# Causal attention on one Trainium2 core: the mask of the transposed scores moves from TensorE to GpSimd, behind the exponential

## The chip, the cores and the metric

The kernel runs on 1 core of one Trainium2 chip. The metric is the time of one execution on the device in microseconds (us), where lower is better. The core's engines run beside each other and hand work over by semaphores: TensorE (PE; its weight loads are shown apart as PEld), VectorE (DVE), ScalarE (ACT), GpSimd (POOL) and SyncE (SP), which only starts DMAs here.

## The reference

Four layers, each an attention or convolution and a feed-forward part, run one after the other on x of 16 x 128 tokens of width 256. The change touches the attention of the last layer alone: causal softmax attention of 16 heads of width 16, where every sequence has 128 tokens, and the keys and the values are the same array, the context.

```python
x = x + tanh(g_xattn[3]) * _L3_xattn_ref(_layernorm(x), ctx, ctx)
...
def _L3_xattn_ref(query, key, value):          # B=16, S=128, 16 heads of 16
    ...
    scores = einsum('bhqd,bhkd->bhqk', q, kj) * SCALE
    causal = j0 + k_off > q_idx
    scores = where(causal, -inf, scores)
    chunk_max = scores.max(axis=-1)
    exp_c = exp(scores - new_m)
    new_s = exp_c.sum(axis=-1)
    out = einsum('bhqk,bhkd->bhqd', exp_c / new_s, vj)
```

## The kernel before, in words

`causal_attention` works on 16 tiles t, one sequence of 128 tokens each. All order is written out by hand: each engine has its own list of instructions, and semaphores say how far the others have come. The stretch lies near the end of the program, between the quantised feed-forward part and `ternary_ffn`.

**For each tile.** GpSimd makes stacks in float16 (high and low parts of a float32): `qs` from the normalised queries, `ks` from the context `cx`, and it copies the values to `vx` with a column of ones. TensorE turns the stacks (`TQ` holds the turned queries, then the turned keys; `T2` the queries with the shift), and ScalarE and VectorE copy them out of PSUM to `qT`, `kT` and `qT2`. The scores are made twice. `scores(t, r)` makes `S1` for half r of the heads (8 heads), query by key, and VectorE takes the maximum of each row from it (`maxima`). The negative maximum goes back into the query stack (`negated`), the stack is turned again, and `shifted_scores(t, r)` makes `ST`, key by query, already shifted by the maximum. ScalarE takes the exponential of `ST` to `E` (`exponentials(t, r)`), and `values(t, r)` multiplies `E` by `vx` into `O`. VectorE copies `O` to `oT` (`evacuate`), TensorE turns it back to `B`, and VectorE divides by the sum (`inv`, `on`) and adds to `X` (`output`).

**The mask.** `masked` puts two matmuls of 512 columns ahead of the eight products of each half: the identity times a table of zeros and a large negative number (`LOW`). Side 0 of the table is for `S1`, side 1 for `ST`.

**What runs beside it.** VectorE also prepares the weights of the next stage for `ternary_ffn`, a piece in each of the tiles 1 to 12, behind `evacuate(t)`: a reduction and small instructions (tiles 1 and 9), four `tensor_scalar` of 256 columns (tiles 2, 3 and 5 to 8; tile 2 has three small ones more), or one or two wide ones (tiles 4 and 10 to 12).

**Order.** TensorE runs three tiles ahead with the turned stacks and two with `S1`. In tile t its list is: `shifted_scores(t,0)`, `turned_back(t-1)`, `shifted_turned(t+1)`, `queries_turned(t+3)`, `scores(t+2,0)`, `shifted_scores(t,1)`, `keys_turned(t+3)`, `values(t,0)`, `scores(t+2,1)`, `values(t,1)`. GpSimd makes the stacks of tile after tile; `vx` has four buffers, so the copy of tile t waits for `values(t-4,1)`.

In the rows the PSUM tiles `S1` and `T2` appear as `ca_S` and `ca_T`, `qT` and `qT2` both as `ca_qT`.

Of the kernel before, what the change touches and what calls it, by code (L numbers as in the profile page):

```python
# [14 lines left out]
P = 128  # L15
# [2895 lines left out]
def causal_attention(nc, sh, a, gate, next_weights):  # L2911
# [13 lines left out]
    AHEAD, SHIFTED = 3, 2  # L2925
    Q = 4
    with ExitStack() as ctx:
# [3 lines left out]
        def sem(n):  # L2931
# [3 lines left out]
        maskf = sb("maskf", [P, 2, HALF, P])  # L2935
        mask = sb("mask", [P, 2, HALF, P], BF16)
# [5 lines left out]
        qs = sb("qs", [P, 4, NH, SLOT], F16)  # L2942
        ks = sb("ks", [P, 2, NH, SLOT], F16)
        vx = sb("vx", [P, 4, NH, CW])
# [16 lines left out]
         s_S1, s_max, s_neg, s_ST, s_E, s_O, s_oT, s_B, s_inv, s_on, s_res) = map(sem, (  # L2961
             "set", "mask", "mask16", "stats", "mv", "std", "rstd", "shift", "norm", "qhi", "qlo", "khi", "klo", "vx", "TQ", "TK", "T2", "qT", "kT",
             "q2", "S1", "max", "neg", "ST", "E", "O", "oT", "B", "inv", "on", "res"))
# [6 lines left out]
        with nc.Block() as block:  # L2970
# [8 lines left out]
            def _(pool):  # L2979
                nc.gpsimd.memset(maskf[:, :, :, :], 0.0).then_inc(s_set, 1)  # L2980
# [5 lines left out]
                nc.gpsimd.affine_select(out=maskf[:, 0, :, :], in_=maskf[:, 0, :, :], compare_op=ALU.is_ge, fill=LOW,  # L2986
                                        base=0, pattern=[[0, HALF], [-1, P]], channel_multiplier=1).then_inc(s_mask, 1)
# [5 lines left out]
                for t in range(NB):  # L2993
                    q = sh.H[:, t, :].rearrange("p (h d) -> p h d", d=HD)
                    k = cx[:, t, :].rearrange("p (h d) -> p h d", d=HD)
                    pool.wait_ge(s_norm, t + 1)
                    if t >= 4:
                        pool.wait_ge(s_T2, t - 3)
                    for slot in (0, 1):
                        last = nc.gpsimd.tensor_copy(qs[:, t % 4, :, slot * HD:(slot + 1) * HD], q)  # L3000
                    last.then_inc(s_qhi, 1)
                    pool.wait_ge(s_qhi, t + 1)
                    nc.gpsimd.tensor_tensor(qs[:, t % 4, :, 2 * HD:3 * HD], q, qs[:, t % 4, :, 0:HD], ALU.subtract).then_inc(s_qlo, 1)
# [9 lines left out]
                    if t >= 4:  # L3013
                        pool.wait_ge(s_O, 2 * (t - 3))
                    nc.gpsimd.tensor_copy(vx[:, t % 4, :, 0:HD], k).then_inc(s_vx, 1)

            @block.scalar
            def _(act):
# [31 lines left out]
                act.wait_ge(s_mask, 2)  # L3050
                nc.scalar.activation(mask[:, :, :, :], maskf[:, :, :, :], ACT.Copy).then_inc(s_mask16, 1)
                normalise(4)
                for t in range(AHEAD):
                    queries(t)
                shifted_queries(0)
                for t in range(NB):
# [6 lines left out]
                    if t + 5 < NB:  # L3063
                        normalise(t + 5)

            @block.vector
            def _(dve):
# [19 lines left out]
                def negated(t):  # L3087
                    dve.wait_ge(s_max, 2 * t + 2)
                    nc.vector.tensor_scalar(qs[:, t % 4, :, PARTS], m[:, t % 2, :], -1.0, None, ALU.mult).then_inc(s_neg, 1)
# [67 lines left out]
            def _(pe):  # L3157
# [5 lines left out]
                def queries_turned(t):  # L3163
                    pe.wait_ge(s_qlo, t + 1)
                    if t:
                        pe.wait_ge(s_kT, t)
                    turn(TQ, qs[:, t % 4, :, :], s_TQ)
# [6 lines left out]
                def shifted_turned(t):  # L3174
# [3 lines left out]
                    turn(T2, qs[:, t % 4, :, :], s_T2)  # L3178

                def masked(out, side, r, rows_used, left, right, done):  # L3180
                    for j in range(2):
                        nc.tensor.matmul(out[:, j, :, :], sh.ident16[:, :], mask[:, side, :, :], start=True, stop=False, skip_group_check=True)
                    for i in range(HALF):
                        for j in range(2):
                            rows = slice(j * SLOT, j * SLOT + rows_used)
                            last = nc.tensor.matmul(out[:, j, i, :], left[rows, r * HALF + i, :], right[rows, r * HALF + i, :],
                                                    start=False, stop=True, skip_group_check=True)
                    last.then_inc(done, 1)

                def scores(t, r):  # L3190
# [5 lines left out]
                    masked(S1, 0, r, PARTS, qT[:, t % 2, :, :], kT[:, t % 4, :, :], s_S1)  # L3196

                def shifted_scores(t, r):
# [4 lines left out]
                    masked(ST, 1, r, PARTS + 1, kT[:, t % 4, :, :], qT2[:, t % 2, :, :], s_ST)  # L3203
# [406 lines left out]
```

## Time and profile before

| what | value |
|---|---|
| median of 3 runs | 2369.03 us (2364.43 to 2369.61) |
| time of the profiled execution | 2351.08 us |
| span of the profiled execution | 2348.4 us |
| stretch of causal attention | 2092.4 to 2242.1 us of the span |
| tiles 0 to 15, from copy to copy of `O` | 2132.10 to 2239.42 us |

The profile is of one execution, and times in it are counted from the start of its span; the time of that execution is 2.7 us longer than the span. In the rows the first two numbers of the timeline are the start and the length in us, xN counts the instructions that a row merges, and the bracket at the end says how long the engine had been idle and who released it.

### The profile page before, as it was taken

The numbers are of one execution on the slowest core, as the hardware profiler recorded it, in microseconds if no ns is written. First come the engines' busy times: TensorE is split into PE (matmuls) and PEld (weight loads), VectorE is DVE, ScalarE is ACT, GpSimd is POOL, SyncE is SP. The second block draws the span as 40 slices with busy tenths as digits, with TensorE's granted clock in tenths as the row PEclk, the third lists the DMA queues.
The fourth block names the chain that finished last, engine by engine and source line by source line (L and its number), as shares of the span: only waits on it lengthen the run. The fifth ranks groups of instructions, "written<-read, shape, count | busy, mean of one in ns | idle before, by whom it ended". The sixth has DMA issues, their size and how long they took to land. (4 is left out here: it accounts for less than half of the span.)

```text
span 2348.4 us, 48779 instructions
## 1 busy us (share of the span) xinstructions
PE 1907.5 (81%) x17593; PEld 1089.6 (46%) x17617; DVE 1671.2 (71%) x2792; ACT 1339.2 (57%) x1808; POOL 866.7 (37%) x730
## 2 busy tenths in 40 slices
PE   3776999999997886899996768888888887658856
PEld 1343656556564564478873432232332323434533
DVE  4776755555555557843346989999999998557875
ACT  3454633333335675643333459999999998445565
POOL 4750000000001460600034437777777778233301
PEclk9887999999997997999998765555555555778988
DMA  7343112212113105312323016666666667010100
GB/s 207 91 174 122 69 65 67 67 67 67 65 68 125 48 3 223 132 42 65 70 70 117 1 36 113 113 111 112 112 113 112 110 113 113 1 72 2 24 17 27
DMA packets 384866, 195.29 MB, mean 83 GB/s; under 512 B 312301, under 2 KB 355311, under 8 KB 382703
## 3 DMA queue, kind: packets, MB, share of 16 engines
q1 hardware_dynamic: 381617, 184.47, 32.8%
q0 software_dynamic: 3072, 8.39, 1.1%
q8 instruction: 119, 1.95, 0.4%
q14 instruction: 58, 0.48, 0.1%
HBM read 94.99 MB, written 23.09 MB: 50 GB/s over the span
## 5 line engine op out<-in xcount | busy, mean ns | idle before, releaser
L2435 POOL CAST qa_pT<-qa_eT 128x2048 bf16<-128x2048 uint8 x256 | 477.6, 1893 | 143.8 <-PE qa_O L2455 127.8
L2501 ACT ACTIVATE qa_e<-qa_scores,qa_nb 128x2048 uint8<-128x2048 f32 x256 | 510.4, 1994 | 4.4
L2445 PE MATMUL qa_S<-qa_kT,qa_qT 32*128 32x512 f16 x1024 | 373.2, 615 | 117.6 <-DVE qa_scores L2512 116.2
L2512 DVE TENSOR_SCALAR_CACHE_REDUCE qa_scores<-qa_S,qa_sq 128x1024 f32<-128x1024 f32 (+1 forms) x256 | 453.4, 1804 | 4.3 <-PE qa_S L2445 3.4
L2445 PEld LDWEIGHTS qa_S<-qa_kT,qa_qT 32*128 32x128 f16 x1024 | 64.7, 108 | 325.7 <-DVE qa_scores L2512 287.9
L1116 POOL MEMSET rms_nothing<- 128x512 f16 x1 | 0.5, 524 | 580.0 <-POOLq L3500 580.0
L973 PE MATMUL moe_G<-hT,moe_W 128*128 (+1 forms) x792 | 193.7, 381 | 7.1 <-DVE moe_zero L941 7.1
L982 PE MATMUL moe_O<-moe_W,moe_ap 128*128 (+1 forms) x1584 | 194.5, 273 | 4.1 <-DVE moe_ap L937 4.1
L913 ACT ACTIVATE moe_ap<-moe_a 128x512 f16<-128x512 f32 x132 | 83.1, 629 | 194.8 <-DVE moe_a L935 194.8
L973 PE MATMUL moe_U<-hT,moe_W 128*128 (+1 forms) x792 | 192.7, 380 | 0.0
L982 PEld LDWEIGHTS moe_O<-moe_W,moe_ap 128*128 128x128 f16 x1584 | 154.4, 98 | 50.6 <-DVE moe_ap L937 3.9
L932 DVE TENSOR_TENSOR moe_t<-moe_sg,moe_wb 128x512 f32<-128x512 f32 x132 | 91.3, 692 | 112.1 <-ACT moe_sg L908 107.6
L2455 PEld LDWEIGHTS qa_O<-qa_V,qa_pT 128*128 128x128 bf16 x4096 | 119.2, 104 | 111.7 <-POOL qa_pT L2435 108.3
L2512 DVE TENSOR_SCALAR_CACHE_REDUCE qa_scores<-qa_S,qa_sq,qa_first_mx 128x1024 f32<-128x1024 f32 x128 | 170.4, 1331 | 0.0
L937 DVE TENSOR_TENSOR moe_ap<-moe_a,moe_ap 128x512 f16<-128x512 f32 x132 | 91.4, 692 | 91.8 <-ACT moe_ap L913 91.8
L908 ACT ACTIVATE moe_sg<-moe_G 128x512 f32<-128x512 f32 x132 | 78.8, 597 | 131.2 <-PE moe_G L973 131.0
L2455 PE MATMUL qa_O<-qa_V,qa_pT 128*128 128x16 bf16 x4096 | 131.1, 175 | 7.6 <-POOL qa_pT L2435 7.6
L1779 PE MATMUL moe_GU<-moe_xs,moe_W 128*128 128x256 f16 x1104 | 130.6, 276 | 3.9 <-issue 3.9
L1704 DVE TENSOR_TENSOR moe_a<-moe_GU,moe_sg 128x512 f32<-128x512 f32 x78 | 53.9, 691 | 104.2 <-PE moe_GU L1779 88.7
L973 PEld LDWEIGHTS moe_U<-hT,moe_W 128*128 (+1 forms) x792 | 77.6, 98 | 94.0 <-issue 0.8
L1588 ACT ACTIVATE moe_ap<-moe_a 128x512 f16<-128x512 f32 x78 | 49.2, 630 | 119.7 <-DVE moe_a L1704 119.7
L1779 PEld LDWEIGHTS moe_GU<-moe_xs,moe_W 128*128 x1104 | 109.0, 99 | 17.9 <-issue 4.2
(438 smaller groups left out, 3377.3 us busy)
## 6 DMA issues: line engine op xcount, KB each, us to landing
moe_wb<-weights_T SPq DMA_DIRECT2D x264, 128.0 KB, 2.8
moe_W<-in_moe_w SPq DMA_DIRECT2D x40, 384.0 KB, 11.8
moe_W<-in_moe_w SPq DMA_DIRECT2D x11, 1152.0 KB, 15.7
moe_xs_rows<-rms_nothing SPq DMA_DIRECT2D x46, 128.0 KB, 1.9
moe_ys_rows<-moe_ys SPq DMA_DIRECT2D x23, 256.0 KB, 2.1
conv_rows<-conv_parts SPq DMA_DIRECT2D x16, 256.0 KB, 3.2
qa_eT<-qa_e SPq DMA_TRANSPOSE x256, 3.1
conv_qst<-conv_rows SPq DMA_DIRECT2D x96, 32.0 KB
```

The costliest lines, as they stand in the source:

```text
L908: nc.scalar.activation(sg[:, u, :], G[:, u, :], ACT.Silu).then_inc(s_sg[u], 1)
L913: nc.scalar.activation(ap[:, u, 0, :], a[:, u, :], ACT.Copy).then_inc(s_hi[u], 1)
L932: nc.vector.tensor_tensor(t1[:, u, :], sg[:, u, :], wb[:, u, :], ALU.mult).then_inc(s_t1[u], 1)
L937: nc.vector.tensor_tensor(ap[:, u, 1, :], a[:, u, :], ap[:, u, 0, :], ALU.subtract).then_inc(s_lo[u], 1)
L973: last = nc.tensor.matmul(X_[:, u, :], sh.W[:, f, wp, base + k * P:base + (k + 1) * P], sh.hT[:, xp, k, bass.ds(c * CT, CT)], start=i == 0 ...
L982: last = nc.tensor.matmul(O[:, t, :], ap[:, u, xp, t * P:(t + 1) * P], sh.W[:, f, wp, 4 * P:TW], start=False, stop=False, skip_group_check ...
L1779: last = nc.tensor.matmul(out[:, half * SLOT_TILE:(half + 1) * SLOT_TILE], W[:, bass.ds(f, 1), wp, base + k * P:base + (k + 1) * P], xs[:, ...
L2435: nc.gpsimd.tensor_copy(pT[:, u % RING, :, :].rearrange("p (b r) q -> p b r q", r=2), pairs).then_inc(s_cast, 1)
L2445: last = nc.tensor.matmul(S[:, banks[i], :], qT[rows, g, t * P:(t + 1) * P], kT[rows, g, parts[i] * QW:(parts[i] + 1) * QW], start=True, s ...
L2455: last = nc.tensor.matmul(O[:, h * HD:(h + 1) * HD], pT[:, u % RING, b, :], V[:, b, h * HD:(h + 1) * HD], start=b == 0, stop=b == NB - 1)
L2501: nc.scalar.activation(e8[:, u % RING, :], scores[:, u % RING, :], ACT.Exp, bias=nb[:, p % 2, i:i + 1], accum_out=sums[:, u:u + 1]).then_i ...
L2512: nc.vector.tensor_scalar(target, S[:, banks[0]:banks[-1] + 1, :], sq[:, t, h:h + 1], so_far, ALU.mult, ALU.max, accum_out=greatest).then_ ...
```

## The change

GpSimd no longer builds the mask's second side, and `ST` is made without the two mask matmuls: its eight products open the accumulation themselves. Behind each exponential a new instruction on GpSimd, `affine_select` over the 128 x 1024 float32 values of `E`, writes zero where the key is later than the query, in place; `values(t, r)` waits for it (`s_cut`) where it waited for the exponential (`s_E`). The query stack gets five buffers instead of four and the values six, the stacks of four tiles are made up front, and GpSimd makes those of tile t+4 between and behind the two cuts of tile t. ScalarE normalises a tile one step earlier. The mask of `S1` stays.

```diff
+    QUERIES, VALUES = 5, 6
...
-        mask = sb("mask", [P, 2, HALF, P], BF16)
+        mask = sb("mask", [P, HALF, P], BF16)
...
-        qs = sb("qs", [P, 4, NH, SLOT], F16)
+        qs = sb("qs", [P, QUERIES, NH, SLOT], F16)
...
-        vx = sb("vx", [P, 4, NH, CW])
+        vx = sb("vx", [P, VALUES, NH, CW])
...
-                nc.gpsimd.affine_select(out=maskf[:, 1, :, :], in_=maskf[:, 1, :, :], compare_op=ALU.is_ge, fill=LOW,
-                                        base=0, pattern=[[0, HALF], [1, P]], channel_multiplier=-1).then_inc(s_mask, 1)
...
+                def value_stack(t):
+                    if t >= VALUES:
+                        pool.wait_ge(s_O, 2 * (t - VALUES + 1))
+                    nc.gpsimd.tensor_copy(vx[:, t % VALUES, :, 0:HD], cx[:, t, :].rearrange("p (h d) -> p h d", d=HD)).then_inc(s_vx, 1)
+
+                def later_keys_cut(t, r):
+                    pool.wait_ge(s_E, 2 * t + r + 1)
+                    e = E[:, r, :, :, :].rearrange("p j i q -> p (j i) q")
+                    nc.gpsimd.affine_select(out=e, in_=e, compare_op=ALU.is_ge, fill=0.0,
+                                            base=0, pattern=[[0, NG], [1, P]], channel_multiplier=-1).then_inc(s_cut, 1)
+
+                for t in range(AHEAD + 1):
+                    query_stack(t)
+                    key_stack(t)
+                    value_stack(t)
+                for t in range(NB):
+                    later_keys_cut(t, 0)
+                    if t + AHEAD + 1 < NB:
+                        query_stack(t + AHEAD + 1)
+                    later_keys_cut(t, 1)
+                    if t + AHEAD + 1 < NB:
+                        key_stack(t + AHEAD + 1)
+                        value_stack(t + AHEAD + 1)
...
                 normalise(4)
+                normalise(5)
...
-                    masked(ST, 1, r, PARTS + 1, kT[:, t % 4, :, :], qT2[:, t % 2, :, :], s_ST)
+                    products(ST, r, PARTS + 1, kT[:, t % 4, :, :], qT2[:, t % 2, :, :], True, s_ST)
...
-                    pe.wait_ge(s_E, 2 * t + r + 1)
+                    pe.wait_ge(s_cut, 2 * t + r + 1)
```

On GpSimd, in the middle of the stretch, the list before has one tile's stacks behind the other: `ca_vx` of one tile, then two casts and a subtraction for the queries and the same for the keys.

```order
L3015 COPY ca_vx<-ca_cx 128x16x16
L3000 CAST ca_qs<-H 128x16x16
L3000 CAST ca_qs<-H 128x16x16
L3003 TENSOR_TENSOR ca_qs<-H,ca_qs 128x16x16
L3009 CAST ca_ks<-ca_cx 128x16x16
L3009 CAST ca_ks<-ca_cx 128x16x16
L3012 TENSOR_TENSOR ca_ks<-ca_cx,ca_ks 128x16x16
```

The changed list has at the same place the two cuts of `E`, the first ahead of the query stack and the second ahead of the key stack and the values.

```order
L3023 AFFINE_SELECT ca_E<-ca_E 128x1024
L2998 CAST ca_qs<-H 128x16x16
L2998 CAST ca_qs<-H 128x16x16
L3001 TENSOR_TENSOR ca_qs<-H,ca_qs 128x16x16
L3023 AFFINE_SELECT ca_E<-ca_E 128x1024
L3010 CAST ca_ks<-ca_cx 128x16x16
L3010 CAST ca_ks<-ca_cx 128x16x16
L3013 TENSOR_TENSOR ca_ks<-ca_cx,ca_ks 128x16x16
L3018 COPY ca_vx<-ca_cx 128x16x16
```

The stacks are the same seven instructions, now split in two by a cut, and each part stands behind a wait for an exponential.

On TensorE one tile before goes as follows, from the second half of `ST` to the `B` of the same tile.

```order
L3182 MATMUL ca_ST<-ca_mask,ident 128x512 x2
L3186 MATMUL ca_ST<-ca_qT,ca_kT 128x128 x8
L3160 MATMUL ca_TQ<-identh,ca_ks 128x128 x8
L3215 MATMUL ca_O<-ca_E,ca_vx 32x128 x8
L3182 MATMUL ca_S<-ca_mask,ident 128x512 x2
L3186 MATMUL ca_S<-ca_kT,ca_qT 128x128 x8
L3215 MATMUL ca_O<-ca_E,ca_vx 32x128 x8
L3182 MATMUL ca_ST<-ca_mask,ident 128x512 x2
L3186 MATMUL ca_ST<-ca_qT,ca_kT 128x128 x8
L3224 MATMUL ca_B<-ident,ca_oT 128x128 x4
```

The same place of the changed list:

```order
L3207 MATMUL ca_ST<-ca_qT,ca_kT 128x128 x8
L3183 MATMUL ca_TQ<-identh,ca_ks 128x128 x8
L3238 MATMUL ca_O<-ca_E,ca_vx 32x128 x8
L3218 MATMUL ca_S<-ca_mask,ident 128x512 x2
L3207 MATMUL ca_S<-ca_kT,ca_qT 128x128 x8
L3238 MATMUL ca_O<-ca_E,ca_vx 32x128 x8
L3207 MATMUL ca_ST<-ca_qT,ca_kT 128x128 x8
L3247 MATMUL ca_B<-ident,ca_oT 128x128 x4
```

The two pairs of mask matmuls ahead of `ST` are gone, and nothing else has changed its place on this engine.

## Rows read from the trace of the kernel before

**Rows 1.** Busy time by engine from copy to copy of `O`, tiles 0 and 5.

```profile
core 0: us, PE busy (x) PEld busy (x) DVE busy (x) ACT busy (x) POOL busy (x), PEclk, DMA share, GB/s
2132.10:2139.49 7.39, 6.50 (x101) 3.93 (x100) 5.24 (x9) 4.47 (x5) 3.10 (x9) 1.00 0.01 2
...
2170.85:2178.34 7.49, 6.53 (x100) 3.93 (x100) 6.95 (x14) 4.47 (x5) 3.24 (x9) 1.00 0.01 3
```

**Rows 2.** Timeline of one tile: from the copy of `O` of tile 5 to tile 6's.

```profile
2170.47 0.75 POOL L3000 CAST ca_qs<-H 128x256 f16<-128x256 f32 x2
...
2170.85 0.68 DVE L3101 COPY ca_oT<-ca_O 128x512 f32<-128x512 f32 x1
2170.95 1.02 ACT L3043 ACTIVATE ca_E<-ca_ST 128x1024 f32<-128x1024 f32 x1 [2.02 <-PE ca_ST L3186]
...
2171.45 2.23 DVE L2887 TENSOR_SCALAR tf_n<-tf_f,tf_h 128x256 f16<-128x256 f32 x4
...
2171.59 0.66 PE L3224 MATMUL ca_B<-ident,ca_oT 128*128 128x128 f32 x4 [0.68 <-DVE ca_oT L3101]
...
2173.64 1.02 ACT L3031 ACTIVATE ca_qT<-ca_TQ 128x1024 f16<-128x1024 f16 x1
...
2173.83 0.60 PE L3182 MATMUL ca_ST<-ca_mask,ident 128*128 128x512 bf16 x2
...
2174.80 1.02 ACT L3043 ACTIVATE ca_E<-ca_ST 128x1024 f32<-128x1024 f32 x1
2174.81 0.61 PE L3160 MATMUL ca_TQ<-identh,ca_ks 128*128 128x128 f16 x8
...
2176.02 0.60 PE L3182 MATMUL ca_S<-ca_mask,ident 128*128 128x512 bf16 x2
...
2176.88 0.64 PE L3215 MATMUL ca_O<-ca_E,ca_vx 128*32 128x128 f32 x16
2176.99 1.22 DVE L3085 TENSOR_REDUCE ca_m<-ca_S 128x8 f32<-128x1024 f32 x1 [0.44 <-PE ca_S L3186]
...
2178.34 0.69 DVE L3101 COPY ca_oT<-ca_O 128x512 f32<-128x512 f32 x1
```

**Rows 3.** Waits of TensorE, 2132 to 2224 us: total, times, longest.

```profile
PE ca_B L3224 <- DVE ca_oT L3101: 8.2, 12, 0.7
```

**Rows 4.** Timeline of the set-up on GpSimd, with VectorE and the first matmuls.

```profile
2092.40 0.96 POOL L2980 MEMSET ca_maskf<- 128x1024 f32 x1 [69.93 <-POOLq L3500]
...
2098.49 1.81 POOL L2983 MEMSET ca_vx<- 128x2048 f32 x1
...
2100.45 0.64 POOL L2986 TENSOR_SCALAR_AFFINE_SELECT ca_maskf<-ca_maskf 128x512 f32<-128x512 f32 x1 [0.16 <-POOL ca_vx L2983]
2100.51 0.60 DVE L3079 SCALAR_TENSOR_TENSOR ca_shift<-ca_mv,ca_rstd 128x4 f32<-128x4 f32 x1
...
2103.44 1.01 PE L3160 MATMUL ca_TQ<-identh,ca_qs 128*128 128x128 f16 x8 [13.45 <-POOL ca_qs L3003]
```

**Rows 5.** Timeline: `tensor_scalar` beside GpSimd (tile 4), and alone.

```profile
2163.90 0.67 POOL L3003 TENSOR_TENSOR ca_qs<-H,ca_qs 128x256 f16<-128x256 f32 x1
2164.05 1.61 DVE L2883 TENSOR_SCALAR tf_f<-tf_f 128x2048 f32<-128x2048 f32 x1
...
2087.65 0.43 DVE L2782 TENSOR_SCALAR qf_hq<-qf_z 128x512 f16<-128x512 f32 x1
...
2216.88 1.22 DVE L2905 TENSOR_SCALAR tf_f<-tf_f 128x2048 f32<-128x2048 f32 x1
```

**Rows 6.** Timeline of the first half of `ST` of tile 0.

```profile
2123.26 1.28 ACT L3043 ACT_TABLE_LOAD   x1
...
2123.30 1.04 PE L3182 MATMUL ca_ST<-ca_mask,ident 128*128 128x512 bf16 x2 [1.12 <-ACT ca_qT L3037]
...
2124.92 1.02 ACT L3043 ACTIVATE ca_E<-ca_ST 128x1024 f32<-128x1024 f32 x1 [0.37 <-PE ca_ST L3186]
```

**Rows 7.** Timeline of the end: the second `O` of tiles 14 and 15.

```profile
2234.02 0.64 PE L3215 MATMUL ca_O<-ca_E,ca_vx 128*32 128x128 f32 x16 [0.69 <-ACT ca_E L3043]
...
2238.71 0.65 PE L3215 MATMUL ca_O<-ca_E,ca_vx 128*32 128x128 f32 x16 [0.54 <-ACT ca_E L3043]
```

More of the change, by code:

```diff
@@ L2934, in causal_attention @@
         cx = sb("cx", [P, NB, D])
-        maskf = sb("maskf", [P, 2, HALF, P])
-        mask = sb("mask", [P, 2, HALF, P], BF16)
+        maskf = sb("maskf", [P, HALF, P])
+        mask = sb("mask", [P, HALF, P], BF16)
         stats = sb("stats", [P, NB, 6])
@@ L2979, in _ @@
             def _(pool):
-                nc.gpsimd.memset(maskf[:, :, :, :], 0.0).then_inc(s_set, 1)
+                nc.gpsimd.memset(maskf[:, :, :], 0.0).then_inc(s_set, 1)
                 nc.gpsimd.memset(qs[:, :, :, :], 0.0).then_inc(s_set, 1)
@@ L3049, in _ @@
                         normalise(2 * c + 1)
-                act.wait_ge(s_mask, 2)
-                nc.scalar.activation(mask[:, :, :, :], maskf[:, :, :, :], ACT.Copy).then_inc(s_mask16, 1)
+                act.wait_ge(s_mask, 1)
+                nc.scalar.activation(mask[:, :, :], maskf[:, :, :], ACT.Copy).then_inc(s_mask16, 1)
                 normalise(4)
+                normalise(5)
                 for t in range(AHEAD):
@@ L3062, in _ @@
                     exponentials(t, 1)
-                    if t + 5 < NB:
-                        normalise(t + 5)
+                    if t + 6 < NB:
+                        normalise(t + 6)
             @block.vector
@@ L3088, in negated @@
                     dve.wait_ge(s_max, 2 * t + 2)
-                    nc.vector.tensor_scalar(qs[:, t % 4, :, PARTS], m[:, t % 2, :], -1.0, None, ALU.mult).then_inc(s_neg, 1)
+                    nc.vector.tensor_scalar(qs[:, t % QUERIES, :, PARTS], m[:, t % 2, :], -1.0, None, ALU.mult).then_inc(s_neg, 1)
                 def keys(t):
@@ L3177, in shifted_turned, with products @@
                         pe.wait_ge(s_q2, t)
[L3178 to L3182, printed above, removed]
+                    turn(T2, qs[:, t % QUERIES, :, :], s_T2)
+                def products(out, r, rows_used, left, right, opens, done):
                     for i in range(HALF):
@@ L3186, in masked @@
                             last = nc.tensor.matmul(out[:, j, i, :], left[rows, r * HALF + i, :], right[rows, r * HALF + i, :],
-                                                    start=False, stop=True, skip_group_check=True)
+                                                    start=opens, stop=True, skip_group_check=True)
                     last.then_inc(done, 1)
@@ L3195, in scores @@
                         pe.wait_ge(s_max, 2 * t + r)
-                    masked(S1, 0, r, PARTS, qT[:, t % 2, :, :], kT[:, t % 4, :, :], s_S1)
+                    for j in range(2):
+                        nc.tensor.matmul(S1[:, j, :, :], sh.ident16[:, :], mask[:, :, :], start=True, stop=False, skip_group_check=True)
+                    products(S1, r, PARTS, qT[:, t % 2, :, :], kT[:, t % 4, :, :], False, s_S1)
                 def shifted_scores(t, r):
@@ L3214, in values @@
                             h = 2 * (r * HALF + i) + j
-                            last = nc.tensor.matmul(O[c * CW:(c + 1) * CW, r * 2 + pair, :], vx[:, t % 4, h, :], E[:, r, j, i, :],
+                            last = nc.tensor.matmul(O[c * CW:(c + 1) * CW, r * 2 + pair, :], vx[:, t % VALUES, h, :], E[:, r, j, i, :],
                                                     start=True, stop=True, skip_group_check=True)
```

24 lines of the change are left out of this document (11 added, 13 removed).

## The prediction

> **What bounds the kernel now.** I read the busy times by tile first, then the timeline of one tile, then who waits for whom. A tile takes 7.39 to 7.49 us [rows 1]. TensorE looks like the bound: it is busy for 6.5 us of it at the full clock, and the change takes four matmuls of 512 columns a tile from it. But the second tile of these rows does the same TensorE work in 0.1 us more, while VectorE's busy time rises from 5.24 to 6.95 us. So two loops of nearly equal length set the pace, and the reader should see that the masks of `ST` lie on neither.
>
> The first loop goes through three engines. `oT` of tile 5 is copied from 2170.85 to 2171.53, and only then may TensorE start `B` at 2171.59, after 0.68 us of idle time [rows 2]; this wait comes in 12 tiles of the middle, 8.2 us in all [rows 3]. Behind `B` come the turned stacks, which ScalarE copies out; its copy of the queries ends at 2173.64 + 1.02 = 2174.66, and the turned keys, which want the same PSUM tile, start at 2174.81. Then follow `O`, the second half of `S1` at 2176.02, its maximum on VectorE at 2176.99, and the next `oT` at 2178.34 [rows 2]. The first `ST` half of a tile stands ahead of `B`, inside the idle 0.68 us; the second, with its mask at 2173.83, lies beside ScalarE's copy. Without weight work (tile 0) this loop takes 7.39 us.
>
> The second loop is VectorE's own list: in tile 5 it is busy for 6.95 us and waits 0.44 us for the second half of `S1` [rows 1, 2], which wants the first maximum and still has its mask. The weight piece is in this loop: four instructions in 2.23 us from 2171.45 [rows 2].
>
> **The change, part by part.** *The masks of ST, removed.* A pair costs TensorE 0.60 us from first to last, about 0.54 from start to start, 1.04 us at the lower clock [rows 2, 6]. In the steady tiles it is hidden twice, by the wait for `oT` and by ScalarE's copy, so I take 0 for 15 tiles, where simple addition would take off 2 x 0.54 x 16 = 17 us.
>
> *The cut, added 32 times.* The trace has the same operation on 512 values, 0.64 us [rows 4]. Twice that is 1.28; the fixed part, 2 x 0.96 - 1.81 = 0.11 from the two fills of 1024 and 2048 values [rows 4], comes once, so 1.17. I take 1.2. A hand-over between engines adds about 0.1 (0.06 from `oT` to `B`, 0.15 from ScalarE to the turned keys [rows 2]).
>
> *Does O wait for it?* The first half: `E` of tile 6 ends at 2171.97 [rows 2], its cut would end at some 2173.3, and that `O` is due only after 2175.3, behind the turned keys. Slack 2 us. The second half is tight. `E` follows ScalarE's copy, which ends at 2174.66, and no longer waits for the longer `ST`: it can start at 2174.6 instead of 2174.80 and end at 2175.6. The cut then runs from 2175.7 to 2176.9, and `O` is ready at 2177.0 instead of 2176.88, 0.15 us late [rows 2]. Queued behind this wait is `ST` of the next tile, which has become 0.54 us shorter. The one who waits for `O` is `oT` at 2178.34: `O` would end at 2177.65, so 0.6 us of cover is left. If the cut took over 1.8 us, it would be on the path with all that is above.
>
> *GpSimd's own list.* Two cuts (2.4) and the stacks (3.24 [rows 1], including its blocked time) make 5.6 of 7.4 us. The stacks are made a tile earlier than they are wanted, and the deeper buffers take their waits away, so no one waits for a stack: 0.
>
> *VectorE beside GpSimd.* This is where a price can hide. In tile 4 a `tensor_scalar` of 2048 values starts at 2164.05 while GpSimd subtracts until 2163.90 + 0.67 = 2164.57, and takes 1.61 us; alone it takes 1.22 [rows 5]. At 2100.51 an instruction on four values takes 0.60 us, until just after GpSimd's `affine_select` ends [rows 4]. So some VectorE instructions stand still while GpSimd works. The Trainium skill says so too (SBUF — State Buffer, "Who interferes with whom"): the two share a pair of ports, and an instruction in a two-port mode, or with two inputs from SBUF, holds it or waits for it as a whole. This trace agrees, with 1.61 against 1.22 us. Read alone, that rule speaks against a change that gives GpSimd 2.4 us more per tile beside a VectorE that is nearly full.
>
> By the rows: four instructions of 256 values would take about 0.3 us each alone (0.43 for 512 and 1.22 for 2048 [rows 5], so about 0.52 us per 1000 values and 0.16 fixed), about 1.0 together with their overlap. They take 2.23, since they alternate with the subtraction, two casts and the next subtraction. After the change, beside the same piece stands the cut of the next tile's first half. `E` of that half starts at about 2170.65, so the cut asks at 2171.75, behind the first and during the second of the four. The third then waits for 1.2 us, the fourth for one cast (0.75 / 2 [rows 2]): the piece ends about 2.25 us after its start, as before. I take +0.06 for each of tiles 3 and 5 to 8. With the cut one place earlier it is +0.3 each. With nobody in the way the piece would shrink to 1.0, but then the first loop holds the tile at 7.39: -0.1 each.
>
> The other pieces: in tiles 1 and 9 a reduction is followed by small instructions, which then fall on the query subtraction, 0 to 0.65 each (0.67 [rows 5]); I take 0.3, as I see no such instruction beside GpSimd. In tile 2 three small ones follow the four, one of them with two inputs like the one that waited at 2100.51 [rows 4]: 0.6 (-0.9 to 0.8). Tile 10 has two of 1024 values and waits for a cut of 1.2 in place of a subtraction of 0.67: 0.5. In tile 12 `output` meets a cut: 0.3 at most, taken. Sum: 0.3 + 0.6 + 0.6 + 0.5 + 0.3 = **+2.3** (-1.4 to +4.7).
>
> *The start.* GpSimd's set-up releases the first matmul at 2103.44 without a pause [rows 4]. Fills: `maskf` half as long (-0.43), `qs` and `vx` 1024 values longer each (+0.83 each, by 1.81 - 0.96 = 0.85 per 1024), one `affine_select` less (-0.64): +0.6. Then TensorE saves the first `ST` mask at the lower clock, 0.97. But ScalarE's table load, 2123.26 + 1.28 = 2124.54, holds the first exponential: it started at 2124.92 [rows 6], so only 0.38 is to be had there, and the way over ScalarE gets 0.2 longer; the way over TensorE, which ends in the wait of VectorE for its third tile, gets 0.4 shorter. I take **-0.4** (-1.0 if the set-up is hidden, +1.2 if the clock rises a few groups of matmuls later).
>
> *The end.* In tiles 14 and 15 nothing covers the cut: both second `O` already wait for `E`, 0.69 and 0.54 us [rows 7]. Each comes 1.3 later, 2.6 in all; between them two pairs of masks go from the path, 1.1. **+1.5** (1.2 to 1.9).
>
> The sum is 2.3 - 0.4 + 1.5 = +3.4 us, so the profiled execution of 2351.1 us would become 2354.5. The median before is 18 us above that execution, and the change adds to it the same: 2369.0 + 3.4 = **2372.4 us**. About 0.2% (4.7 us) is what a measurement can tell from no change here.
>
> **The rivals.**
>
> *A, the cut in front of VectorE.* The same lock, on the wrong side: if `E` of the next first half is done before the second of the four instructions starts, the cut stands ahead of three of them, +0.3 in five tiles; the small instructions take their full waits (0.65 in tiles 1 and 9, 0.8 in tile 2), tile 10 pays 0.85 because `output` then meets the query subtraction, tile 12 its 0.3. That is 4.7, with the end and the start +5.8, 2375. It decides from a cut that asks before 2171.7 in the time of [rows 2]. For it: the cut asks within 0.1 us of that. Against: the alternation in [rows 2] never held VectorE for more than one GpSimd instruction at a time.
>
> *B, TensorE was the bound after all.* If the 1.08 us of masks per tile were on the path, the stretch would shorten by up to 17 us, 2352. For it: TensorE is busy for 6.5 of 7.4 us. Against: the two waits above, each longer than what the mask leaves.
>
> *C, the clock falls.* All masks are full-size matmuls, and TensorE would be busy for about 5.4 of 7.4 us at the full clock. The granted clock was 1.00 in both tiles, 2.4 GHz [rows 1]. At 1.2 GHz the pair of masks takes 1.04 instead of 0.60 us [rows 2, 6], a factor of 1.7; 5.4 us become 9.3, and a tile takes at least 2 us longer: 13 tiles, +25 us or more, 2395. The Trainium skill (TensorE: Matmul & The Clock Gate, "What's actually happening") says that the default is the lower clock and that activity releases it, so that less work could cost more time; no run here shows where it turns.
>
> **How the numbers follow.** The forecast gets 0.58, rival A 0.30, rival B 0.08, rival C 0.04. The bounds of the terms reach from -1.4 - 1.0 + 1.2 = -1.2 to 4.7 + 1.2 + 1.9 = +7.8. The three runs before lie between 4.6 us below and 0.6 above their median, so I give 4 below and 3 above: 2364 to 2380, which takes in A and leaves out B and C. Slower by over 0.2% needs +4.7: A, C and nothing of the forecast, 0.34; faster is B and a little of the scatter, 0.09; the rest, 0.57, is no change.
>
> **What would show it.** `affine_select` on `E` takes 1.1 to 1.3 us, 32 times. The wait of `B` for `oT` grows by about 0.3 a tile, and TensorE's busy time in a tile falls to some 5.4 us while the tile stays at 7.4 to 7.5. The second `O` of tiles 14 and 15 comes 1.3 us behind `E`. The pieces of four instructions keep 2.1 to 2.6 us. I am wrong if the tiles fall below 7.3 us (then `ST` was on the path), if `oT` waits for `O` (the cut is longer than I think), or if `tensor_scalar` pieces last 3 us.

## The result: slower by 0.33%, and the profile after

The changed kernel takes 2377.03 us (median of 20 runs, 2370.75 to 2387.03) where the kernel before takes 2370.30 (20 runs, 2364.43 to 2377.32). The ratio is 1.0033, 95% interval 1.0021 to 1.0044: 7.8 us more (5.0 to 10.4; the two medians alone differ by 6.7), where +3.4 was forecast; the median lies inside the range, 4.6 us above the forecast.

In the profiled execution (2374.57 us, span 2372.8) the stretch from GpSimd's first fill to the copy of `O` of tile 15 takes 153.9 us, where it took 147.0. The two profiled executions are 23.5 us apart; nearly all of what is not in this stretch lies ahead of it, in parts of the program that the change does not touch. The parts of the stretch: up to the first copy 39.59 instead of 39.70; tiles 0 to 12 102.60 instead of 98.05 (+4.55); from the copy of tile 13 to that of tile 15 11.68 instead of 9.27 (+2.41). Busy time by engine from copy to copy in the kernel after, tiles 0, 4, 5, 6 and 14, with the columns of [rows 1] (PEclk is the mean granted clock, 1.00 for 2.4 GHz):

```profile
2148.77:2156.38 7.61, 5.44 (x95) 3.71 (x96) 5.29 (x9) 4.36 (x6) 5.44 (x10) 1.00 0.01 2
...
2180.78:2189.28 8.50, 6.93 (x95) 4.83 (x96) 6.32 (x11) 4.35 (x6) 6.15 (x10) 0.80 0.01 2
2189.28:2196.89 7.61, 5.51 (x95) 3.71 (x96) 7.07 (x13) 4.60 (x6) 5.69 (x11) 1.00 0.00 1
2196.89:2204.89 8.00, 5.51 (x95) 3.71 (x96) 7.46 (x13) 4.24 (x6) 5.42 (x10) 1.00 0.01 3
...
2257.22:2263.05 5.83, 4.32 (x52) 2.54 (x50) 1.86 (x4) 2.05 (x2) 2.18 (x2) 0.50 0.01 3
```

TensorE lost 1.0 us of work a tile, as meant (5.51 for 6.53 in tile 5), and the tile got longer. In tile 4 the granted clock is 0.80: part of that tile ran at 1.2 GHz, and the same matmuls were busy for 6.93 us. Tiles 7 and 10 read 0.80 too (8.49 and 8.35 us), the last one 0.50; before, every tile reads 1.00. Such a stretch below 1.00 is called a fall from here on.

GpSimd's cuts, then two waits of TensorE from 2148 to 2241 us, tiles 0 to 11 (total, times, longest), in the kernel after:

```profile
L3023 POOL TENSOR_SCALAR_AFFINE_SELECT ca_E<-ca_E x32: 1091/1091/2111, 2143.2 to 2260.8; 128x1024 f32<-128x1024 f32 x32
```
```profile
PE ca_B L3247 <- DVE ca_oT L3124: 14.9, 12, 1.4
...
PE ca_O L3238 <- POOL ca_E L3023: 0.5, 2, 0.2
```

The first row gives the shortest, median and longest cut in ns: it takes 1.09 us where nothing stands in its way. The wait of `B` for the copy of `O` went from 0.68 to 1.24 us a tile [rows 3]: the removed mask turned into waiting. `O` hardly waits for a cut in these tiles.

VectorE, GpSimd and `B` behind the copy of `O` of tile 4 and around those of tiles 5 and 6, kernel after:

```profile
2181.39 1.22 DVE L2883 TENSOR_SCALAR tf_f<-tf_f 128x2048 f32<-128x2048 f32 x1
2181.44 2.11 POOL L3023 TENSOR_SCALAR_AFFINE_SELECT ca_E<-ca_E 128x1024 f32<-128x1024 f32 x1 [0.60 <-ACT ca_E L3065]
2181.52 1.01 PE L3247 MATMUL ca_B<-ident,ca_oT 128*128 128x128 f32 x4 [1.22 <-DVE ca_oT L3124]
...
2188.66 0.67 POOL L3013 TENSOR_TENSOR ca_ks<-ca_cx,ca_ks 128x256 f16<-128x256 f32 x1
2189.00 0.40 DVE L3112 TENSOR_SCALAR ca_qs<-ca_m 128x16 f16<-128x16 f32 x1
...
2190.01 0.66 PE L3247 MATMUL ca_B<-ident,ca_oT 128*128 128x128 f32 x4 [1.09 <-DVE ca_oT L3124]
...
2196.69 0.32 DVE L3112 TENSOR_SCALAR ca_qs<-ca_m 128x16 f16<-128x16 f32 x1
2196.89 0.68 DVE L3124 COPY ca_oT<-ca_O 128x512 f32<-128x512 f32 x1
2197.43 1.09 POOL L3023 TENSOR_SCALAR_AFFINE_SELECT ca_E<-ca_E 128x1024 f32<-128x1024 f32 x1 [0.48 <-ACT ca_E L3065]
2197.49 2.74 DVE L2887 TENSOR_SCALAR tf_n<-tf_f,tf_h 128x256 f16<-128x256 f32 x4
```

And `negated` of the same place in the kernel before:

```profile
2170.76 0.20 DVE L3089 TENSOR_SCALAR ca_qs<-ca_m 128x16 f16<-128x16 f32 x1
```

`negated`, 16 values a row, takes 0.40 us beside the subtraction of the keys, where it took 0.20 in the kernel before, there beside two casts [rows 2]; it stands ahead of the copy of `O` in VectorE's list. In tile 6 the cut starts 0.06 ahead of the four instructions, and they take 2.74 us instead of 2.23 [rows 2]: rival A's case. The slow matmuls of tile 4 begin with `B`, behind its wait of 1.22 us (0.68 before [rows 2]), and so they do in tiles 7 and 10; but in tile 5 `B` waits 1.09 us and runs at the full clock.

The end, second `O` of tile 14 and both of tile 15, kernel after:

```profile
2254.16 1.02 ACT L3065 ACTIVATE ca_E<-ca_ST 128x1024 f32<-128x1024 f32 x1
2255.25 1.09 POOL L3023 TENSOR_SCALAR_AFFINE_SELECT ca_E<-ca_E 128x1024 f32<-128x1024 f32 x1 [2.13 <-ACT ca_E L3065]
2256.40 0.78 PE L3238 MATMUL ca_O<-ca_E,ca_vx 128*32 128x128 f32 x16 [2.29 <-POOL ca_E L3023]
...
2260.09 1.08 PE L3238 MATMUL ca_O<-ca_E,ca_vx 128*32 128x128 f32 x16 [0.46 <-POOL ca_E L3023]
2261.90 1.08 PE L3238 MATMUL ca_O<-ca_E,ca_vx 128*32 128x128 f32 x16 [0.73 <-POOL ca_E L3023]
```

`O` of tile 14 starts 1.22 us after `E` ends, as forecast; the `O` of tile 15 take 1.08 instead of 0.65 us [rows 7], at the lower clock.

### The profile page after: what moved, and what is told of

Read it like the earlier page. It is cut to its first block and busy times, and to the rows that moved or that the text cites. A ratio compares the mean times of both kernels' runs of the same rounds, so it can differ in the third digit from the quotient of the medians.

```text
span 2372.8 us, 48688 instructions
## 1 busy us (share of the span) xinstructions
PE 1900.9 (80%) x17537; PEld 1091.5 (46%) x17553; DVE 1671.9 (70%) x2792; ACT 1337.3 (56%) x1808; POOL 904.2 (38%) x761
## 5 line engine op out<-in xcount | busy, mean ns | idle before, releaser
L2512 DVE TENSOR_SCALAR_CACHE_REDUCE qa_scores<-qa_S,qa_sq 128x1024 f32<-128x1024 f32 (+1 forms) x256 | 464.7, 1892 | 4.3 <-PE qa_S L2445 3.4
L2512 DVE TENSOR_SCALAR_CACHE_REDUCE qa_scores<-qa_S,qa_sq,qa_first_mx 128x1024 f32<-128x1024 f32 x128 | 181.8, 1420 | 0.0
L1540 POOL DMA_INDIRECT H<-moe_ys_rows,moe_slot x32 | 30.7, 959 | 235.9 <-DMA moe_ys_rows<-moe_ys 217.5
```

The lines of the kernel that those rows point to most:

```text
L2512: nc.vector.tensor_scalar(target, S[:, banks[0]:banks[-1] + 1, :], sq[:, t, h:h + 1], so_far, ALU.mult, ALU.max, accum_out=greatest).then_ ...
```

## The experiments

All runs in one table; each ratio is to runs of the kernel before that were timed beside it. "Stretch" is the time from GpSimd's first fill to the copy of `O` of tile 15 in the profiled execution, against the 147.0 us of before; the falls are those tiles of 0 to 12 whose mean granted clock is below 1.00.

| kernel | ratio to before (95%) | in us | stretch | falls |
|---|---|---|---|---|
| changed | 1.0033 (1.0021 to 1.0044) | +7.8 | +6.9 | 4, 7, 10 |
| e1_filler | 1.0024 (1.0010 to 1.0039) | +5.7 | +5.8 | none |
| dead_first | 1.0039 (1.0021 to 1.0056) | +9.2 | +5.2 | none |
| e2_no_cut | 0.9998 (0.9981 to 1.0016) | -0.5 | -1.0 | 2 |
| e3_last_two_masked | 1.0011 (0.9997 to 1.0026) | +2.6 | +4.1 | 4, 7 |
| b_deep | 1.0016 (1.0004 to 1.0027) | +3.8 | +1.9 | none |
| b_later | 0.9988 (0.9975 to 1.0002) | -2.8 | -2.1 | none |
| a_later | 1.0019 (1.0006 to 1.0031) | +4.5 | +2.0 | 1, 2, 6, 9, 10 |
| a_later_masked | 1.0007 (0.9998 to 1.0016) | +1.7 | +0.8 | 1, 2, 3, 6, 9, 10 |
| no_cut_later | 0.9972 (0.9961 to 0.9982) | -6.6 | -5.1 | 1, 2, 4, 10 |
| s1_open | 0.9950 (0.9931 to 0.9969) | -11.9 | -11.3 | none |
| s1_open_later | 0.9942 (0.9922 to 0.9962) | -13.7 | -13.7 | 2 |
| both_open | 1.0001 (0.9988 to 1.0015) | +0.2 | +1.1 | 0, 2, 3, 7, 8, 11, 12 |

My theory after the result: the forecast's terms hold, and short falls of the clock come on top because TensorE has less to do. The rivals: the falls are chance; the longer waits for the cuts make them; the cut costs more than was reckoned.

**e1_filler: the masks put back as dead work.**

```diff
+                    for j in range(2):
+                        nc.tensor.matmul(ST[:, j, :, :], sh.ident16[:, :], mask[:, :, :], start=True, stop=True, skip_group_check=True)
                     products(ST, r, PARTS + 1, kT[:, t % 4, :, :], qT2[:, t % 2, :, :], True, s_ST)
```

> The changed kernel, with the two mask matmuls of 512 columns put back ahead of each half of ST as dead work: they write the same PSUM tile, and the products then open the accumulation over them, as in the change. TensorE so does the work of the kernel before, and the cuts of E stay. If the granted clock falls in tiles 4, 7, 10 and at the end because the masks were taken from TensorE: PEclk stays 1.00 in all tiles from 0 on, tiles 4, 7 and 10 fall from 8.35 to 8.50 us to about 7.5, the end of tiles 14 and 15 gets 0.5 to 1 us shorter or stays (the dead pair costs 0.54 a half there), and the time is about 3 us below the changed kernel's: 2373 to 2374, a ratio to the kernel before of about 1.001 to 1.002. If the falls of the clock are chance or come from something else: they stay, and the time is that of the changed kernel or up to 1 us more, 2377 to 2378.

Tiles 4 and 7, and from tile 13's copy to tile 15's, in this kernel:

```profile
2192.95:2200.48 7.53, 6.56 (x100) 3.93 (x100) 6.35 (x11) 4.40 (x5) 5.78 (x10) 1.00 0.01 2
...
2215.89:2223.76 7.87, 6.91 (x108) 3.93 (x100) 7.33 (x14) 4.54 (x6) 5.64 (x11) 1.00 0.00 0
...
2261.34:2267.09 5.75, 4.08 (x65) 2.38 (x64) 2.39 (x5) 2.98 (x3) 2.19 (x2) 1.00 0.48 91
2267.09:2273.14 6.05, 3.84 (x56) 1.79 (x54) 2.49 (x5) 2.05 (x2) 2.19 (x2) 0.95 0.00 0
```

The clock holds in all of tiles 0 to 12, which take 100.13 us: 2.5 less than in the changed kernel although TensorE does 1.08 us more in each, and 2.1 more than before. The end takes 11.80 us, 2.5 more than before with the same masks and nearly the full clock: that is what two cuts on the path cost. The start got 1.3 longer than the changed kernel's, which I had not expected, so the stretch as a whole is only 1.0 shorter than there.

**dead_first: half of that dead work**, only ahead of the first half of `ST`, in tiles 0 to 13.

```diff
+                    if r == 0 and t < NB - 2:
+                        for j in range(2):
+                            nc.tensor.matmul(ST[:, j, :, :], sh.ident16[:, :], mask[:, :, :], start=True, stop=True, skip_group_check=True)
```

> The changed kernel with half of the dead work of the earlier experiment: the pair of mask matmuls only ahead of the first half of ST, which lies in TensorE's wait for the copy of O, and only in tiles 0 to 13. TensorE so has 0.54 us a tile less than before. If the falls of the clock come from the work that was taken away and half of it is enough to hold the clock: PEclk 1.00 in tiles 0 to 12, tiles 4, 7 and 10 at 7.5 to 8.0, the stretch 2 to 3 us shorter than the changed kernel's; where it falls at the end the second half of tile 15 is as in the changed kernel. If half is not enough: one to three falls stay, with 0.5 to 0.9 us each.

Again no fall in tiles 0 to 12, 100.22 us. At the end the clock reads 0.74 and 0.59, and 12.18 us go there. The time does not show the gain: 9.2 us above before (5.0 to 13.3), where e1_filler is 5.7 above (2.4 to 9.2), so the timed runs tell neither of the two from the changed kernel.

**e2_no_cut: the cuts taken out** (later keys are left in the sums).

```diff
-                    e = E[:, r, :, :, :].rearrange("p j i q -> p (j i) q")
-                    nc.gpsimd.affine_select(out=e, in_=e, compare_op=ALU.is_ge, fill=0.0,
-                                            base=0, pattern=[[0, NG], [1, P]], channel_multiplier=-1).then_inc(s_cut, 1)
...
-                    pe.wait_ge(s_cut, 2 * t + r + 1)
+                    pe.wait_ge(s_E, 2 * t + r + 1)
```

> The changed kernel without the 32 cuts of E on GpSimd: the later keys are left in the sums, so the output is not the reference's. All waits and the order of the stacks stay, so what changes is the time of the cuts and GpSimd's work beside VectorE. My theory, that the cut costs about 2.6 us at the end (two second halves of O that wait 1.3 longer) and 2 to 3 us in the loop by holding VectorE, and that the clock costs another 2 to 3 us that have nothing to do with the cut: second O of tiles 14 and 15 about 1.3 us earlier each, pieces of VectorE no longer behind a cut (tile 2 below 8.3, tile 6 at 7.5, tile 10 below 7.8 unless the clock falls), the falls of the clock stay at 2 to 4 places, time 2371 to 2373. Rival, that taking the masks from ST pays as soon as nothing stands in the way (masks on the path): tiles 7.0 us or less, 2365 or less. Second rival, that the falls of the clock come from the longer waits for the cut: they go with it, tiles 7.4 to 7.5, no place below 1.00, about 2369.

Tiles 5 and 6, and the last one, in this kernel:

```profile
2188.88:2196.27 7.39, 5.49 (x96) 3.70 (x96) 6.62 (x13) 4.36 (x6) 3.39 (x7) 1.00 0.00 1
2196.27:2203.67 7.40, 5.49 (x96) 3.71 (x96) 6.63 (x14) 4.37 (x6) 3.39 (x7) 1.00 0.01 2
...
2253.25:2256.86 3.61, 2.52 (x52) 1.49 (x48) 1.86 (x4) 2.05 (x2) 0.00 (x0) 1.00 0.02 5
```

With the mask free of charge and 1.0 us less work on TensorE, a tile takes 7.40 us, the first loop's length [rows 1]; only the last tile, with no cover, gets the 1.08 us of its masks. So the masks were worth nothing in the loop. The clock falls in tile 2 and again between the copies of tiles 13 and 14 (0.69), two falls where there were four. In time the loss is gone with the cuts: -0.5 us (-4.5 to 3.8) against +7.8 (5.0 to 10.4). That interval takes in my time and the second rival's (2369), and that rival's tiles without any fall did not come out. Whether the cuts add to the falls stays open; they are not needed for them, as no_cut_later shows below.

**e3_last_two_masked: tiles 14 and 15 as before.**

```diff
-                for t in range(NB):
+                for t in range(NB - LAST):
                     later_keys_cut(t, 0)
...
+                    if t >= NB - LAST:
+                        for j in range(2):
+                            nc.tensor.matmul(ST[:, j, :, :], sh.ident16[:, :], mask2[:, :, :], start=True, stop=False, skip_group_check=True)
```

> The changed kernel, with tiles 14 and 15 masked on TensorE as before and without a cut there; the mask's second side is built on GpSimd between the set-up and the first cut, and copied to bfloat16 by ScalarE in tile 8. My theory of the end (each of the two second halves of O waits 1.3 for its cut, and two pairs of masks come back at 0.54 each): copy of O of tile 13 to that of tile 15 falls from 11.7 us to 9.9 to 10.2 if the clock falls there all the same, to 9.3 (the value before) if it does not; time 1.5 to 2.4 below the changed kernel's, about 2375. Rival, that the end is set by the clock alone: 11.2 us or more, no difference in the time beyond 0.5 us.

The end is back at 4.59 + 4.68 = 9.27 us with the clock at 1.00, and the ratio at 1.0011. Tiles 4 and 7 fall to 0.80 as in the changed kernel (8.53 and 8.40 us), tile 10 does not, though `B` waits 1.22 us there too: the falls recur, and the wait of `B` alone does not make one.

**b_deep: the buffers alone** (in the kernel before, `qs` of five and `vx` of six).

```diff
-        qs = sb("qs", [P, 4, NH, SLOT], F16)
+        qs = sb("qs", [P, 5, NH, SLOT], F16)
...
-        vx = sb("vx", [P, 4, NH, CW])
+        vx = sb("vx", [P, 6, NH, CW])
```

> The kernel before with the buffers of the change alone: five query stacks and six values instead of four and four, nothing else. GpSimd then runs further ahead of the tile that VectorE works on, and the second loop of the prediction (VectorE's list) should get rid of some of the subtractions that stand beside its pieces. If the pieces of four instructions are held by GpSimd: where GpSimd is done or elsewhere they fall from 2.23 to between 1.0 and 1.7 us, tiles 3 and 5 to 8 go from 7.49 to 7.40 (the first loop then holds them), tile 4 as before, time 0.5 to 1.5 us below the kernel before, ratio 0.9993 to 1. Rival, that the stacks only move and meet the pieces in the same way: tiles 7.49, ratio 1.000 within 0.001. Second rival, that the buffers themselves cost what the changed kernel lost (two longer fills in the set-up): start from first fill to first copy of O 39.7 to 41.4, ratio 1.0007.

VectorE in this kernel, from `negated` ahead of the copy of tile 2 on, and `negated` a tile later:

```profile
2171.43 0.51 DVE L3089 TENSOR_SCALAR ca_qs<-ca_m 128x16 f16<-128x16 f32 x1
2171.82 0.68 DVE L3101 COPY ca_oT<-ca_O 128x512 f32<-128x512 f32 x1
2172.42 1.13 DVE L2879 TENSOR_SCALAR tf_f<-tf_f,tf_r 128x256 f32<-128x256 f32 x4
...
2179.13 0.46 DVE L3089 TENSOR_SCALAR ca_qs<-ca_m 128x16 f16<-128x16 f32 x1
```

The piece falls to 1.13 us, near the 1.0 of the prediction, but now `negated` stands beside the subtraction (tile 2) or the casts of the keys (tiles 3 to 8) and takes 0.51 and 0.46 instead of 0.20. The piece is in one loop, `negated` in both: tiles 3 to 8 take 7.64 us. All my cases missed that. The start, 40.39 us, lies where the second rival put it (39.7 to 41.4). So the deeper buffers alone cost time, 3.8 us (0.9 to 6.4), before any cut is added.

**b_later, a_later, a_later_masked, no_cut_later: the first loop opened.** In four kernels `B` moves behind the turned stacks.

```diff
-                    if t:
-                        turned_back(t - 1)
                     if t + 1 < NB:
                         shifted_turned(t + 1)
                     if t + AHEAD < NB:
                         queries_turned(t + AHEAD)
+                    if t:
+                        turned_back(t - 1)
```

b_later is the kernel before with it:

> The kernel before (masks on TensorE, four buffers), with one move in TensorE's list: turned_back(t-1), which waits for the copy of O, stands behind queries_turned(t+3) instead of ahead of shifted_turned(t+1). If the first loop of the prediction (copy of O, B, turned stacks, ScalarE's copies, keys, O) holds the tile at 7.40: the turned stacks start about 0.7 us of waiting and 0.66 us of B earlier, and the tile falls to what the next bound leaves, TensorE's 6.5 us of work or VectorE's list of 6.95 us less what it waits; I expect tiles of 6.7 to 7.2 us, 3 to 8 us less than the kernel before, ratio 0.9965 to 0.9987. Rival, that VectorE's list holds the tile as well and only the tiles without weight work get shorter: tiles 3 and 5 to 8 stay at 7.3 or more, at most 1.5 us less, ratio 0.9994 or more.

Its tiles 0 and 5:

```profile
2160.18:2166.88 6.70, 6.42 (x103) 3.88 (x100) 4.89 (x9) 4.37 (x5) 3.12 (x9) 1.00 0.01 2
2198.20:2205.70 7.50, 6.43 (x100) 3.88 (x100) 6.96 (x14) 4.36 (x5) 3.25 (x9) 1.00 0.01 3
```

Both loops are seen apart: tile 0, without weight work, falls from 7.39 to 6.70, and tile 5 stays at 7.50, held by VectorE's list. In the tiles the rival was right; the time, with an interval of 0.9975 to 1.0002, tells neither case from the other. The changed kernel with the move:

> The changed kernel with the same move of turned_back(t-1) behind queries_turned(t+3). If the removed masks were worth nothing only because the first loop held the tile: tiles get shorter than those of the kernel before with the same move, since TensorE has 1.08 us less to do in each; 6.5 to 7.0 us, 8 us less than the changed kernel or more. If VectorE beside GpSimd's cuts is the bound then: tiles of 7.0 to 7.5 us, 2 to 6 us less than the changed kernel and no better than the kernel before with the move. The granted clock: TensorE would be busy for a larger share of a shorter tile, so fewer falls; if as many come, the move gives back up to 3 us less.

Tile 0 takes 6.77 us and tile 5 7.48, as b_later's, with five falls: the removed masks are worth nothing behind the second loop either. With tiles 14 and 15 masked besides:

> The changed kernel with the move of turned_back(t-1) and with tiles 14 and 15 masked on TensorE, without a cut there. The two edits touch different tiles, so I expect their sum: the time of the changed kernel with the move less 2.4 to 4 us. If it comes out below the kernel before, it is a version of the change that pays; whether it also beats the kernel before with the move tells if the cut is worth its place in the steady tiles. Rival: the falls of the clock move to other tiles and eat the difference, so that it is within 1 us of the changed kernel with the move alone.

The end is better by 1.8 us (8.68 for 10.45), but six tiles fall, and the stretch is 1.2 shorter, not 2.4: the rival's falls. The timed runs, 1.7 us above before against 4.5, are 2.8 apart with overlapping intervals and do not decide it. Without cuts and with the move (later keys left in):

> The changed kernel without the 32 cuts (the later keys are left in the sums, so the output is not the reference's) and with the move of turned_back(t-1). It shows what the change could give at best, a mask that costs nothing. If the first loop held the tile at 7.40 and TensorE's work is the next bound: tiles fall well below those of the kernel before with the move, to 6.0 to 6.6 us, the time to 2352 to 2360. If VectorE's list is the next bound: tiles of 6.7 to 7.0 us, the same as the kernel before with the move within 2 us. If neither loop was it: tiles stay at 7.40.

Tile 0 takes 6.47 us, tiles 5 to 8 7.17. The 7.17 lies above the 6.7 to 7.0 of my second case, and four tiles fall without a single cut. It is what the change gives with a free cut, the falls included, and in tiles 5 to 8, where the clock holds, VectorE's list is the limit, busy for 6.63 us, not TensorE, which is busy for 5.46.

**s1_open: the other mask removed instead.** In the kernel before, `S1` loses its masks and `ST` keeps them. The maximum is taken over all keys; it only shifts the exponent, which the division by the sum takes out again (unless a later key's score is so much the largest that all exponentials underflow).

```diff
-                    for j in range(2):
-                        nc.tensor.matmul(out[:, j, :, :], sh.ident16[:, :], mask[:, side, :, :], start=True, stop=False, skip_group_check=True)
+                    if side:
+                        for j in range(2):
+                            nc.tensor.matmul(out[:, j, :, :], sh.ident16[:, :], mask[:, side, :, :], start=True, stop=False, skip_group_check=True)
...
-                                                    start=False, stop=True, skip_group_check=True)
+                                                    start=not side, stop=True, skip_group_check=True)
```

> The kernel before, with the other mask removed: the two mask matmuls ahead of each half of S1, not those of ST. The maximum is then taken over all keys, later ones too; it is only the shift of the exponent, which falls out when O is divided by the sum, and ST keeps its mask, so the same function is computed. TensorE loses as much work as in the change, 1.08 us a tile, and nothing is added. The mask of the second half of S1 stands in both loops of the prediction (VectorE waits 0.44 us for it, and the maximum behind it comes before the next copy of O). If the place of a mask decides: tiles 3 and 5 to 8 fall from 7.49 to 7.0 to 7.1, tiles 0 and 11 from 7.40 to 6.9, 5 to 7 us in the stretch where the granted clock holds, less 0.5 to 0.9 for each tile in which it falls; ratio 0.997 to 0.9985. Rival, that the work decides and a removed mask is worth nothing wherever it stands: tiles stay at 7.40 or more. Second rival, that the clock takes back the gain: falls in four tiles or more, ratio 0.999 or more.

Its tiles 0 and 5, and VectorE's second maximum after the copy of the keys:

```profile
2141.95:2148.81 6.86, 5.54 (x98) 3.71 (x96) 5.17 (x10) 4.36 (x5) 3.12 (x9) 1.00 0.01 2
2178.05:2185.01 6.96, 5.61 (x97) 3.71 (x96) 6.86 (x13) 4.37 (x5) 3.25 (x9) 1.00 0.00 1
```
```profile
2176.09 0.68 DVE L3095 COPY ca_kT<-ca_TQ 128x1024 f16<-128x1024 f16 x1
...
2176.71 1.23 DVE L3085 TENSOR_REDUCE ca_m<-ca_S 128x8 f32<-128x1024 f32 x1
```

As much work taken from TensorE as in the change, from another place: every tile from 0 to 12 is half a microsecond shorter, VectorE's wait of 0.44 us for the second half of `S1` is gone, and the clock holds. The start takes 35.31 instead of 39.70 us, where six of these pairs stand, most of them at the lower clock; my range had left that out. This kernel beats both, with a ratio of 0.9950. With the move of `B`:

> The kernel before without the masks of S1 (the maximum over all keys, which is only the shift) and with turned_back(t-1) behind queries_turned(t+3). The first edit shortens both loops, the second the first one alone. Tiles without weight work 6.2 to 6.3, tiles with four instructions of weight work 7.0 (VectorE's list, 6.95 us busy), 8 to 11 us less than the kernel before if the clock holds, ratio 0.9955 to 0.997; with falls of the clock in three or four tiles 0.997 to 0.998. Rival, that VectorE beside GpSimd's stacks holds the tiles at 7.3 or more: not better than the kernel before without the masks of S1 alone.

Tile 0 takes 5.99 us and tile 5 still 6.96; 0.9942, the fastest tried, though the two intervals overlap.

**both_open: no mask on TensorE**, the changed kernel without those of `S1`.

```diff
-                    for j in range(2):
-                        nc.tensor.matmul(S1[:, j, :, :], sh.ident16[:, :], mask[:, :, :], start=True, stop=False, skip_group_check=True)
-                    products(S1, r, PARTS, qT[:, t % 2, :, :], kT[:, t % 4, :, :], False, s_S1)
+                    products(S1, r, PARTS, qT[:, t % 2, :, :], kT[:, t % 4, :, :], True, s_S1)
```

> The changed kernel without the masks of S1 as well (the maximum over all keys, which is only the shift; the cuts of E do the masking): TensorE does no mask work at all, some 4.5 us a tile. It asks whether the change is worth something once the masks on the path are gone. By what the earlier runs showed the two edits add up: start about 35.3 us as without S1's masks, tiles with four instructions of weight work 7.0 plus 0.1 to 0.3 for the cuts beside VectorE, tiles 14 and 15 about 2.6 us longer than before, and falls of the granted clock in two places or more (0.5 to 0.9 each), so that the stretch is 4 to 8 us longer than with S1's masks removed alone: 2362 to 2367, ratio 0.996 to 0.9985. If the clock hangs on the amount of TensorE's work and this is far too little: falls in six tiles or more, 10 us longer, ratio 0.999 or more. Rival, that TensorE's work is the bound after S1's masks are gone, so that now the change pays: shorter than without S1's masks alone, ratio below 0.995.

Tiles 0, 5 and 8 of this kernel:

```profile
2149.28:2157.43 8.15, 6.84 (x96) 5.24 (x92) 5.33 (x9) 4.68 (x6) 4.90 (x8) 0.65 0.00 0
...
2188.85:2196.14 7.29, 4.66 (x92) 3.48 (x92) 7.19 (x14) 4.37 (x6) 5.38 (x11) 1.00 0.01 3
2210.70:2218.85 8.15, 6.80 (x96) 5.25 (x92) 7.32 (x13) 4.69 (x6) 5.36 (x10) 0.65 0.00 0
```

Seven falls, and the time is that of the kernel before: on top of the better kernel the change costs 12 us. The case that the clock hangs on the amount of work came out, and the rival that TensorE would be the bound fell: at the full clock tile 5 takes 7.29, more than s1_open's 6.96.

## Why the prediction was near, and what it missed

**The masks of `ST` at 0: right.** e2_no_cut settles it, 7.40 us a tile with no cut and no mask. Rival B (2352) fell with it, and b_later and s1_open show the two loops that hold the tile.

**The cut: right.** 1.09 us (1.2 taken), `O` in the loop waits 0.5 us in all.

**The steady tiles, +2.3: right as a sum, not in its parts, and so in part by luck.** Where the clock held, with the cuts in place, tiles 0 to 12 took 2.1 (e1_filler) and 2.2 us (dead_first) more than before, though with dead work that shifts the tiles' own times. In the changed kernel tiles 1 and 9 cost nothing (0.3 each forecast), tile 2 0.44 (0.6), tile 12 0.08 (0.3); tile 6 lost 0.51, by rival A's lock, and tile 0 lost 0.22, with `negated` at 0.42 beside GpSimd. That one I had not costed at all: "so no one waits for a stack: 0" was true of the stacks and false of VectorE, as b_deep shows by itself. The Trainium skill (SBUF — State Buffer, "Who interferes with whom") says that of a VectorE instruction in a two-port mode and a GpSimd instruction the one that issues first holds the shared ports for its whole length, and the other waits. The trace agrees: in tile 6 above the cut came first, and in tile 4, where VectorE came first, its 2048 values took 1.22 us instead of 1.61 [rows 5] and the cut took the 2.11.

**The start, -0.4: nearly.** -0.11; the first matmul came 0.78 us later behind the first fill than before, where +0.6 was forecast.

**The end, +1.5: right, then the clock.** With e1_filler's 2.5 us for two cuts less 1.1 for the two pairs of masks it is +1.4; measured were 2.41, with the clock at 0.96 and 0.50.

**The step that failed: rival C.** I had it as all or nothing, all tiles at the lower clock for 25 us, with a chance of 0.04, and put no clock into the sum. It came in small: three short falls in the loop and one at the end. By the differences above they cost 102.60 - 100.13 = 2.5 us and about 1.0 us, in all as much as the whole forecast of +3.4; that makes the 6.9 of the stretch. By these sums of profiles the term that I had dropped is half of the loss. That it carries the loss past 0.2% is not shown: e1_filler holds the clock in the loop, and its stretch is still 5.8 us longer than before, with 1.2 of that in its start.

**Which outcome, and the range.** I gave "no change" 0.57 and "slower by over 0.2%" 0.34. The measured 0.33% (0.21 to 0.44) is the less likely of the two, so the time in the range owes something to a range of 16 us.

**How firmly.** That the cuts cost time is shown by the timed runs, e2_no_cut's against the changed kernel's. That the falls of tiles 0 to 12 go with TensorE's lost work is what the profiles show, one execution of each kernel: no fall in the five kernels that keep these masks or put half or all of them back as dead work, one to six in seven of the eight that lack one of the two masks, seven where both were gone. It is not the work alone: s1_open has as little and holds the clock, in a shorter tile. Nor do the runs part the lost work from the longer wait that it leaves: `B` waits 1.24 us a tile in the changed kernel, 0.67 in e1_filler and 0.74 in dead_first, and 0.69 in s1_open. The wait is not needed for a fall, as the slow matmuls of tile 2 in s1_open_later follow on others almost without a pause. What sets the moment of a fall, and what the falls cost in the median, stays open, since the timed runs do not tell kernels with dead work from the changed one.

## What to carry to other kernels

Ask of every instruction removed which loop it stands in: 1.08 us a tile were worth nothing in front of `ST` and half a microsecond in front of `S1`, where VectorE waited for them. When work is taken from TensorE and it already waits, put a partial fall of its clock into the sum as a term, not as an all-or-nothing case: here single tiles fell, not the whole loop. When GpSimd's work is moved or added, look at every small instruction of VectorE in the loop that it will now stand beside, the one ahead of the hand-over first.

## What the hardware showed that I had not expected

- TensorE's granted clock fell inside a steady loop for a part of a tile at a time (mean 0.80 in tiles 4, 7 and 10), though each of its tiles had the same matmuls.
- An instruction of VectorE on 16 values a row took 0.20 us alone and up to 0.63 (both_open) beside GpSimd's subtraction and copy; beside two casts it took 0.20 in the kernel before and 0.46 in b_deep.
- `affine_select` on 1024 values took 1.09 us where 512 took 0.64 [rows 4]; by these two, an estimate, 0.19 of it is fixed.
